# Two transformer layers on one core: two ScalarE steps moved in the dense attention, and the dense experts put into hardware loops with a copied operand

### What is the reference?

```python
h = _layernorm(x) * (1 + ca) + sa
x = x + ga * attention(h)
h = _layernorm(x) * (1 + cb) + sb
x = x + gb * experts(h)
```

```python
hid = relu(einsum('td,edh->teh', xf, ew1) + eb1)
y = einsum('teh,ehd->ted', hid, ew2) + eb2
out = einsum('te,ted->td', dense_w, y)
```

### What does the change do?

It has two parts, in different stages.

In stage 1, on ScalarE, `high(b + 2)` moves from behind `exp(b, 2)` to ahead of it, and `square(b + 3)` from behind `exp(b, 4)` to ahead of it.

In stage 2, the groups that were written out (2 to 13, on ScalarE 2 to 15, on GpSimd 0 to 15) run in hardware loops of two groups a turn. Since TensorE's source of `weights` would depend on the group, GpSimd first copies the group's part of `comb3` into one of two halves of a new tile `ccur`; a new semaphore `c` says when, and `weights` waits for it. GpSimd's copy of group g + 1 is issued at the head of its `one(g)`.

```diff
+        ccur = [sb("ccur0", [P, 2, GT, 3 * E0], BF16)]
...
             def experts(l, E):        # GpSimd
                 s = exp_s[l]
 
-                def one(g, par):
+                def current(g, par, first=False):
+
+                    if not first:
+                        pool.wait_ge(s["cT"], g - 1)
+                    pool.tensor_copy(ccur[l][:, par],
+                                     comb3[l][:, bass.ts(g, GT)].rearrange("p t r e -> p t (r e)")).then_inc(s["c"], 1)
+
+                def one(g, par, nxt=True, first=False):
+                    if nxt:
+                        current(g + 1, 1 - par, first)
                     for e in range(1, E):
                         pool.wait_ge(s["term"], E * g + e + 1)
                         pool.tensor_tensor(acc[:, par, :], acc[:, par, :], term[:, e % 2, :],
                                            ALU.add).then_inc(s["acc"], 1)
                         if e + 1 < E:
                             pool.drain()
 
-                for g in range(NG):
-                    one(g, g % 2)
+                current(0, 0, True)
+                one(0, 0, first=True)
+                one(1, 1)
+                with pool.Fori(1, NG // 2 - 1) as i:
+                    for par in range(2):
+                        one(2 * i + par, par)
+                one(NG - 2, 0)
+                one(NG - 1, 1, nxt=False)
...
                 for b in range(B):        # ScalarE, dense
                     exp(b, 0)
                     exp(b, 1)
-                    exp(b, 2)
                     if b + 2 < B:
                         high(b + 2)
+                    exp(b, 2)
                     exp(b, 3)
-                    exp(b, 4)
                     if b + 3 < B:
                         square(b + 3)
+                    exp(b, 4)
                     if b >= 3:
                         normal(b - 3)
...
-                for g in range(2, NG):        # ScalarE, experts
-                    one(g, g % 2)
+                with act.Fori(1, NG // 2) as i:
+                    for par in range(2):
+                        one(2 * i + par, par)
...
-                for g in range(2, NG - 2):        # VectorE, experts
-                    one(g, g % 2)
+                with dve.Fori(1, NG // 2 - 1) as i:
+                    for par in range(2):
+                        one(2 * i + par, par)
...
                 def weights(g, par, first=False):        # TensorE
 
+                    pe.wait_ge(s["c"], g + 1)
                     if not first:
                         pe.wait_ge(s["done"], g - 2)
                     for t in range(GT):
                         last = pe.transpose(bank[7][0:3 * E, 0:GTOK // 2].bitcast(BF16)[:, t * P:(t + 1) * P],
-                                            comb3[l][:, GT * g + t].rearrange("p r e -> p (r e)"), identb[:])
+                                            ccur[l][:, par, t, :], identb[:])
...
-                    pe.wait_ge(s["cE"], min(g + 3, NG))
+                    pe.wait_ge(s["cE"], min(g + 3, NG) if isinstance(g, int) else g + 3)
...
-                for g in range(2, NG - 2):        # TensorE, experts
-                    one(g, g % 2)
+                with pe.Fori(1, NG // 2 - 1) as i:
+                    for par in range(2):
+                        one(2 * i + par, par)
```

More of the change, by code:

```diff
@@ L251, in program @@
                                 "stat3 z3 z3T h3 lo3 lg xin back row")]
-        exp_s = [sems("exp", 0, "cT cE hid relu lo row rowE y term acc turn done")]
+        exp_s = [sems("exp", 0, "c cT cE hid relu lo row rowE y term acc turn done")]
         rt_s = sems("route", 0, "sel pos posE m2 ex slot count counts table blank blanked rows0 rows1")
```

### What did one profiled run look like?

The page is one execution under the profiler, slowest core; times in us unless marked ns, Lnnn a source line. Parts: engine busy times, 40 slices in busy tenths (PEclk is TensorE's granted clock), DMA queues, the critical chain, the costliest instruction groups (busy, mean ns, idle before and its releaser), DMA issues.

```text
span 1867.6 us, 38682 instructions
## 1 busy us (share of the span) xinstructions
PE 1590.4 (85%) x12775; PEld 812.6 (44%) x12775; DVE 1286.5 (69%) x3330; ACT 1159.9 (62%) x1846; POOL 889.6 (48%) x1699
## 2 busy tenths in 40 slices
PE   1979999999994999968999999999999724999970
PEld 1843444444432344423444444444444312766750
DVE  6546677777755788864676677776677653777758
ACT  1437778788773889953556566565555353787850
POOL 2344444545431233333444435847548553666654
PEclk9999999999997999978999999999899856999995
DMA  6012112112111990012221222322223222322328
GB/s 198 1 21 49 35 35 41 41 35 44 38 35 46 373 386 31 1 45 49 49 46 41 41 46 48 74 46 58 47 50 71 73 79 97 91 91 86 91 72 259
DMA packets 234370, 142.96 MB, mean 77 GB/s; under 512 B 183939, under 2 KB 201347, under 8 KB 233157
## 3 DMA queue, kind: packets, MB, share of 16 engines
q1 hardware_dynamic: 222464, 120.67, 24.8%
q0 software_dynamic: 9088, 18.89, 3.2%
q10 hardware_dynamic: 2628, 1.00, 0.2%
HBM read 38.64 MB, written 59.90 MB: 53 GB/s over the span
## 4 chain that ended last, share of the span: by engine, by line
PE 46%; DVE 10%; issue 4%; POOL 3%; DVEq 1%; ACT 1%; DMA 1%; POOLq 1%; SPq 0%; ACTq 0%
PE OP L2142 8%; PE OP L2316 6%; PE SP L2301 5%; DVE mx L1319 5%; PE OP L2007 5%; PE SP L1987 4%; PE M L2105 4%; PE M L2080 2%; PE SP L2122 2%; PE M L2096 2%; PE M L2101 2%; POOL h_dram L483 2%; PE OP L2154 1%; PE M L1997 1%; PE M L2291 1%
## 5 line engine op out<-in xcount | busy, mean ns | idle before, releaser
L856 ACT ACTIVATE pt<-SP 128x768 f32<-128x768 f32 x256 | 207.4, 810 | 252.5 <-PE SP L2122 252.4
L1319 DVE TENSOR_REDUCE mx<-M 128x2 f32<-128x512 f32 (+1 forms) x384 | 257.8, 682 | 107.3 <-PE M L2105 104.2
L522 POOL TENSOR_SCALAR_AFFINE_SELECT pt<-pt 128x256 f32<-128x256 f32 x512 | 198.9, 413 | 266.6 <-ACT pt L856 264.8
L748 ACT ACTIVATE pt<-SP 128x1024 f32<-128x1024 f32 x256 | 256.2, 1020 | 78.0 <-PE SP L1887 78.0
L553 POOL DMA_INDIRECT y_dram<-hT,dest x156 | 150.2, 963 | 113.6 <-DVE hT L1612 77.1
L1906 PE MATMUL OP<-pt,vs 128*32 128x256 f32 x1408 | 185.2, 385 | 0.0
L954 ACT ACTIVATE pt<-SP,b 128x512 f16<-128x512 f32 x156 | 107.3, 688 | 87.8 <-PE SP L2301 61.5
L483 POOL DMA_INDIRECT h_dram<-hT,slot x128 | 129.8, 1014 | 57.8 <-issue 31.7
L2142 PE MATMUL OP<-pt,vs 128*32 128x128 f32 (+1 forms) x1408 | 149.8, 335 | 4.9 <-POOL pt L522 4.9
L1606 DVE TENSOR_TENSOR pt<-vs,pt 128x512 f16<-128x512 f32 x156 | 107.8, 691 | 56.2 <-ACT vs L955 56.1
L643 POOL TENSOR_TENSOR st<-st,ksT 128x512 f32<-128x512 f32 x48 | 72.0, 1500 | 153.1 <-DVE ksT L1737 153.0
(11 more groups left out here) (324 smaller groups left out, 3381.5 us busy)
## 6 DMA issues: line engine op xcount, KB each, us to landing
h_dram<-shared SPq DMA_DIRECT2D x8, 4488.0 KB, 33.7
hT<-h_dram SPq DMA_DIRECT2D x39, 264.0 KB
rows<-g_dram SPq DMA_DIRECT2D x4, 2048.0 KB, 7.3
pt<-y_dram SPq DMA_DIRECT2D x32, 256.0 KB, 3.6
x_sb<-in_x SPq DMA_DIRECT2D x8, 512.0 KB, 8.8
pt<-in_w SPq DMA_DIRECT2D x4, 1024.0 KB, 5.7
out<-x_sb SPq DMA_DIRECT2D x16, 256.0 KB, 3.0
y_dram<-hT,dest POOLq DMA_INDIRECT x156
```

What stands on the lines that cost most here:

```text
L522: last = pool.affine_select(out=diag, in_=diag, compare_op=ALU.is_ge, fill=0.0, base=0, pattern=[[0, 2], [1, P]], channel_multiplier=-1)
L748: act.activation(pt[:, u % 4], SP[u % 2][:], ACT.Exp, scale=SCALE).then_inc(s["exp"], 1)
L856: act.activation(pt[:, u % 4, :, 0:384], SP[u % 2][:, :, 0:384], ACT.Exp, scale=SCALE).then_inc(s["exp"], 1)
L1319: dve.tensor_reduce(to, M[:, k % 2, :].rearrange("p (j k) -> p j k", j=4 if k < 4 else 2), AX.X, ALU.max).then_inc(s["mred"], 1)
```

### What were the times without the change?

| | us |
|---|---|
| median of 3 runs | 1873.56 |
| lowest and highest run | 1869.96 and 1873.67 |
| the profiled execution | 1869.96 |
| its span in the profile | 1867.6 |
| busy: TensorE (PE) | 1590.4 (85%) |
| busy: VectorE (DVE) | 1286.5 (69%) |
| busy: ScalarE (ACT) | 1159.9 (62%) |
| busy: GpSimd (POOL) | 889.6 (48%) |

### Faster or slower?

Change in run time: +3.0%.

| | before | after |
|---|---|---|
| median, us | 1871.76 (4 runs, 1868.39 to 1873.67) | 1929.36 (4 runs, 1925.83 to 1932.81) |
| the profiled execution, us | 1869.96 | 1927.27 |
| its span, us | 1867.6 | 1925.5 |
| mean granted clock | 0.938 | 0.934 |

The change made the kernel slower: 1.0302 of the time before, interval 1.0271 to 1.0333, or 57.6 us. The forecast was 49 us more and a time of 1920 (1896 to 1944). Ten further executions of the changed kernel, outside the medians above, took 1917.42 to 1936.15 us.

What follows compares the result with a forecast made beforehand. Both changed stages were taken to run at TensorE's pace, so any wait of TensorE is paid in full. Stage 1's 31 us and stage 2's 18 us made 49 us more, 1920 us, range 1896 to 1944.

Steps and rivals of the forecast that it cites:

- both stalls: TensorE stalls at `score(b, 4)` in stage 1, 31 us, and at `weights` in stage 2, 18 us; chance 0.62.
- Stage 1, 31 us forecast: `high` waits for `unit`, delaying `exp(b, 2)` and so `score(b, 4)`; net 1.07 us a batch; bounds 22 and 39.
- rival (e): The new gaps let TensorE's clock fall, 17 us more, 1937 us in all; chance 0.07.
- Stage 2, 18 us forecast: `weights` waits 1.3 us for GpSimd's late copy in each of 14 groups; bounds 13 and 29 us.
- registers, over five hand-overs: Stage 2: counts held in registers delay the chain up to the copy by 0.2 us in all; bounds 0 and 0.44.
- the copy by itself: Stage 2: GpSimd's copy of 48 elements a partition, taken at 0.2 us, between nothing and a 0.29 us cast.
- up to 0.43 can come on top: Stage 2: extra copy time beside VectorE's work, from an addition taking 1.70 us there and 1.27 with memory to itself.
- The loops at nothing: Stage 2: branch and register work of the loops hidden under queued work, cost 0; uncovered, 3 us at most.
- Rival (d): Stage 2: the loops' code is fetched again at each turn, 10 us on top, 1930 us; chance 0.08.
- (a): Only stage 1 stalls, since the copy is sooner than read: 1901 us; chance 0.12.
- (b): Only stage 2 stalls, since `high` is cheap where it now is: 1888 us; chance 0.05.
- Rival (c): Stage 1: the wait before `turn` goes and nothing replaces it, so faster, 1861 us; chance 0.06.

Runs made afterwards that it cites:

- the first two experiments: First: kernel before plus stage 1's two ScalarE moves, 1899.77 us, ratio 1.0168. Second: changed kernel with ScalarE's old order, 1905.38 us, ratio 1.0181.
- the second and the fourth experiment: Second: changed kernel with ScalarE's old order, 1905.38 us, ratio 1.0181. Fourth: the same with all groups written out, no loops, 1891.73 us, ratio 1.0110.

### Why the prediction came out right

The time lies in the forecast range, and both stalls are where they were forecast. One term, the copy's, missed what holds it, and part of the measured difference lies in a stage for which no step had anything.

**Stage 1, 31 us forecast, 31.1 measured at the start of stage 2.** The mechanism is the one forecast: `high` stays where `unit` lets it start and holds the exponential back. Its parts were a little off and cancel. The mean stall was to be 1.37 us and is 1.23; net of the 0.30 before `turn`, which did go, the period was to grow by 1.07 and grew by 0.99, so batches 4 to 28 give 24.8 and not 26.8. The four batches ahead of them give 192.81 - 188.71 = 4.1 (forecast 4.3). The missing 2.2 us come behind batch 28, where I had forecast nothing. 0.4 of them belong to the copy: the first `weights` of stage 2, which before waits 13.11 us for a DMA queue, waits 13.49 for the first copies, which come behind that queue (the kernels with ScalarE's order alone and with `high` alone have 13.12 and 13.11). In batch 29 the stall is absorbed, as I said, but the granted clock is lower:

```profile
566.16:580.00 13.84, 11.08 (x72) 4.30 (x72) 6.98 (x21) 7.14 (x12) 5.46 (x20) 0.75 0.13 28
```

Before it was 0.87 in the 12.71 us from 537.29 to 550. This is rival (e) in small: at a half of the clock for 3.6 us more (13.84 x 0.25 x 2 = 6.9 against 12.71 x 0.13 x 2 = 3.3), some 1.8 us by this estimate, which with 24.8, 4.1 and 0.4 gives the 31.1. In the 25 batches with their stalls of 1.2 us it doesn't happen; the clock is 1.00.

**Stage 2, 18 us forecast, 21.6 measured, of which 20.4 are waits.** The place, the partner and the count of 14 are as forecast; one term was mis-sized. For a full stall:

```
                                       forecast   measured
copy can start after TensorE comes       0.86       0.73   (without loops: 743.38 - (744.12 - 1.47))
registers, over five hand-overs          0.20       0.09   (with loops: 730.63 - (731.37 - 1.56) = 0.82)
hand-over                                0.08       0.06   (731.31 to 731.37)
the copy by itself                       0.20       0.22
held until VectorE's `low` ends          0          0.46   (0.68 - 0.22)
sum                                      1.34       1.56
```

The copy's own length was well taken. What failed is "up to 0.43 can come on top", which I had put into the upper bound alone and left out of the value: it comes on top in every group, and in full. It could have been seen: this is VectorE in the group of the earlier trace rows, with a `low` until 693.09, where GpSimd's addition ends at 692.54.

```profile
691.88 1.21 DVE L1720 TENSOR_TENSOR pt<-vs,pt 128x512 f16<-128x512 f32 x1 [0.47 <-ACT vs L972]
```

From these rows alone the copy would end at 693.09 + 0.08 and the wait be about 1.56. I charged contention only to what was already slow, and didn't ask what runs beside the new operation. Two other terms were too high, by 0.13 and 0.11, and hide half of the miss: without them the forecast stall would have been 1.1 us against 1.56, so it is partly luck that it came as near as 1.3. The first two stalls are short (20.4 - 12 x 1.56 = 1.7 for both), so the mean is 1.46. The last 1.2 us of the 21.6 are no waits. A full group takes 14.54 us, which is 0.06 more than 12.92 and 1.56; in fourteen groups that is 0.8. About 0.4 (16.00 x 0.13 less 17.00 x 0.10, an estimate) is a start at a lower clock, which the next rows, before and after, show.

```profile
608.00:625.00 17.00, 17.00 (x72) 6.27 (x70) 10.80 (x15) 14.67 (x26) 2.54 (x2) 0.90 1.00 374
```

```profile
639.00:655.00 16.00, 16.00 (x66) 5.81 (x65) 9.44 (x14) 13.48 (x24) 2.12 (x2) 0.87 1.01 378
```

**The loops at nothing** was right, and the loops with the early copy show it by measurement: the whole difference of all loops and copies is within 0.21% either way. That holds where the engines have work queued; on the chain that TensorE waits for, the loops cost the 0.09 us a group of the table. Rival (d) is refuted for loops of this size: TensorE takes six turns and is busy for 170.00 of 170.00 us. The Trainium skill ("Runtime: NRT & Kernel Launch", Instruction fetch mechanics) has a taken branch stop the engine for a fetch when its target lies outside the two resident blocks; no stop of that kind shows here, and whether one would with longer bodies no run here tests.

**Rivals (a) and (b)**, one stall alone, fell with the first two experiments: each part costs its own. **Rival (c)** had one thing right, the vanished wait of 7 us, but the stall that takes its place is four times as long, as reckoned.

**What no step had.** The last 5.7 us are in the causal stage. Without them the sum would read 31 + 18 = 49 against 31.1 + 21.6 + 0.4 - 0.9 = 52.2. The length of that untouched stage differs from trace to trace, always with the clock. Here with the order alone, the second and the fourth experiment:

```profile
866.40:1454.60 588.20, 557.92 (x4728) 267.95 (x4728) 408.66 (x972) 334.89 (x570) 308.00 (x629) 0.98 0.26 51
```

```profile
862.00:1467.00 605.00, 574.93 (x4728) 273.68 (x4728) 409.88 (x973) 334.89 (x570) 307.65 (x629) 0.95 0.24 49
```

```profile
856.30:1465.20 608.90, 578.43 (x4727) 275.76 (x4728) 408.41 (x972) 335.58 (x570) 309.03 (x629) 0.94 0.24 49
```

From 588.2 to 608.9 us, with idle time of 30.1 to 30.5 us throughout: all of it is TensorE's busy time at a granted clock of 0.98 to 0.94. The copy without loops shows how much that is in one kernel: its profiled execution took 1907.23 us, its four others 1889.54 to 1892.55, which is 20 to 23 over the kernel before, as its 19.9 us of waits would have it. So the time of one execution can't be read as finely as the 0.2% that I took for it.

**Still open** is why the loops alone measured 36 us (1900.03 to 1909.77) with 20.4 us of waits. In their trace 5.8 us are lost ahead of stage 2, where that kernel does what the one before does (stage 2 starts at 614.06 and not 608.27), and 11.5 in the causal stage, nearly all of it as busy time of TensorE on the same work. With it stays open whether stalls in one stage make low-clock stretches in a later one likelier. The four traces with the late copy have causal stages of 599.2, 605.0, 608.9 and 603.6 us (the changed kernel, the loops alone, the copy without loops, the copy twice). All eight without it are shorter: 593.5 before, 592.6 with the early copy, 588.2 with the order alone, 588.1 with `high` alone, 591.9 with `square` alone, 592.9 with `normal` first, 590.7 with that and loops, 588.1 with `normal` in even batches. That speaks for a tie to the late copy, and so against taking the last 5.7 us for mere chance; the four shorter runs of the copy without loops speak against it. There is one trace of each, and no run here isolates it.

### What carries over to other kernels?

When an operation is moved ahead in an in-order queue, first find when its input is ready: if that doesn't move, the operation stays where it was in time and all that it jumped over is late instead. A helper copy for a loop belongs in the queue where its engine is idle long before the result is wanted, and not at the head of the next step, which is the tail of the last one. Cost a small GpSimd operation that reads SBUF from the end of the VectorE operation beside it where that one has two SBUF inputs, and not from its own length.

### What did the runs show of the hardware?

GpSimd's copy of 48 bf16 elements a partition takes 0.22 us alone or beside a VectorE operation that reads PSUM, and 0.48 to 0.78 beside one with two SBUF inputs, where it ends 0.07 to 0.09 us after that operation. Hardware loops of two groups on four engines at once cost nothing measurable where the engines have work queued (ratio 0.9998), and 0.08 to 0.09 us a group on the chain that TensorE waits for. In the run with two copies, five of seven waits of 1.9 us were followed by a stretch at a lower granted clock that cost 1.6 us, and none of the waits of 1.58 us or less. And a stage whose code is untouched differs by 20 us of 600 between the traces of two kernels, with the same idle time, by the granted clock.
